# Attention stage: values projected by token and reordered by DMA, mixing in array quarters, the output product of a pair placed behind the next pair's scores

### What is the reference?

```python
h = h + _L0_attn_ref(_layernorm(h, axis=-1), ...)
...
q = _merge_heads(x @ w_q, h)
k, v = jnp.split(x @ w_kv, 2, axis=-1)
...
dots = jnp.einsum('bnie,bnje->bnij', blq, blk)          # local: three buckets of keys
attn = jax.nn.softmax(dots, axis=-1)
local_out = jnp.einsum('bnij,bnje->bnie', attn, blv).reshape(b, lh, t, dh)
...
feats = jnp.concatenate([bq.sum(2), bk.sum(2)], axis=-1)
R = jax.nn.relu(jnp.einsum('bud,bdv->buv', feats, W))
R = jax.nn.softmax(R, axis=-1)
bk_r = jnp.einsum('buv,bvtd->butd', R, bk)
bv_r = jnp.einsum('buv,bvtd->butd', R, bv)
bk2 = jnp.concatenate([bk_r, bk], axis=2)
bv2 = jnp.concatenate([bv_r, bv], axis=2)
dots2 = jnp.einsum('buie,buje->buij', bq, bk2) * dh ** (-0.5)
sink_out = jnp.einsum('buij,buje->buie', softmax(dots2), bv2).reshape(b, sh, t, dh)
...
return out @ w_out + b_out
```

### What does the change do?

Values are no longer turned by TensorE. For two pairs at a time they are projected with the tokens on the partitions (weights as the moving operand, 256 columns wide); SyncE then writes them to memory in DRAM and reads them back in the order of the attention products, or moves them by half or whole buckets between partitions for the local pairs. Mixed values go the same way. Keys are mixed by products of 64 rows, 64 columns and 64 elements; values by four products of 512 elements with the weights spread over two halves. Bucket sums are products of the summed input with the projection weights on TensorE. The output product of a pair comes after the next pair's first two scores, and the attention of a pair after the next pair's projection and mixing. Loops are written out. The second layer norm stands among the steps of the last pair before it and reads x directly.

```diff
@@ tiles
-    v_t = sb("v_t", [P, SEQ + 2 * BK])
-    v_by_t = sb("v_by_t", [P, SEQ])
-    v_bk = sb("v_bk", [P, BK // 2, P])
-    v_tok = [sb(f"v_tok{i}", [P, ST, P]) for i in range(2)]
+    v_two = sb("v_two", [P, 2, ST, P])
+    v_by_tile = [sb(f"v_by_tile{i}", [P, ST, P]) for i in range(2)]
...
+    own_rows = nc.dram_tensor("a_own_rows", (2, SEQ, P), F32, kind="Internal").ap()
+    mixed_rows = nc.dram_tensor("a_mixed_rows", (SEQ, P), F32, kind="Internal").ap()
@@ sync
+        def write_own():
+            for ab in range(2):
+                sp.dma_start(own_rows[ab].rearrange("(p m) c -> p m c", m=ST), v_two[:, ab]).then_inc(v_written, 16)
+        def write_mixed(n):
+            sp.wait_ge(mix_read, n * 8 + 8)
+            sp.dma_start(mixed_rows.rearrange("(p m) c -> p m c", m=ST), v_mixed[:]).then_inc(mixed_written, 16)
+        def read_values(i):
+            by_tile = own_rows[i % 2].rearrange("(t p) c -> p t c", p=P)
+            for half in (slice(0, ST // 2), slice(ST // 2, ST)):
+                sp.dma_start(v_by_tile[0][:, half], by_tile[:, half]).then_inc(v_moved[0], 16)
...
+            if mixes(nxt):
+                sp.wait_ge(v_moved[1], moved_by(i))
+                write_mixed(sort_number(nxt))
+            sp.wait_ge(pv_done, units_before(nxt))
+            if mixes(nxt):
...
+                read_values(nxt)
+                read_mixed(nxt)
+            else:
+                shifted_values(nxt)
@@ tensor
+        def project_values(d):
...
+                for k in range(2):
+                    m = 2 * j + k
+                    for kc in range(DC):
...
+                        mm = passes(ring[:, j % 4, k * D:(k + 1) * D], ys, (wv_hi[:, kc, :], wv_lo[:, kc, :]), kc == 0, kc == DC - 1)
+                mm.then_inc(v_done, 1)
+        def bucket_sums(i):
...
+                    mm = pe.matmul(quad[:, 3, kind * NB:(kind + 1) * NB], w_stage[:, kind, kc * P:(kc + 1) * P], y_sum[:, kc, :],
...
-            for c in range(first, last):
+            for c in range(4):
                 for k in range(4):
...
-                        src = (own_keys, v_t[:, BK:BK + SEQ], v_by_t[:], mixed_t)[c // 4][:, t * P:(t + 1) * P]
-                    tr = pe.transpose(ring[:, bank_of(c), k * P:(k + 1) * P], src, ident[:])
+                    tr = pe.transpose(ring[:, c, k * P:(k + 1) * P], own_keys[:, t * P:(t + 1) * P], ident[:])
...
+        def mix(i):
+            n = sort_number(i)
+            pe.wait_ge(r_two_done, n + 1)
+            for k in range(2):
+                tr = pe.transpose(quad[:, 3, (2 + k) * P:(3 + k) * P], r_two[:, k, :], ident[:])
+            tr.then_inc(r_turned, 1)
+            pe.wait_ge(turned_read, n * 4 + 4)
+            for half in range(2):
+                pe.wait_ge(r_ready, n * 2 + half + 1)
+                for m in range(8):
+                    for h in range(2):
+                        for r in range(2):
+                            rows = slice(h * NB, (h + 1) * NB)
+                            mm = pe.matmul(quad[r * DH:(r + 1) * DH, h * 2 + half, m * NB:(m + 1) * NB],
+                                           k_bk[rows, half * 8 + m, r * DH:(r + 1) * DH], r_t[rows, r * NB:(r + 1) * NB], start=True, stop=True)
+                mm.then_inc(mix_done, 2)
+            pe.wait_ge(v_read, (i // 2) * 8 + 8)
+            for half in range(2):
+                for r in range(2):
+                    pe.wait_ge(mix_read, n * 8 + (half * 2 + r + 1))
+                    mm = pe.matmul(quad[:, r * 2 + half, :].rearrange("p (m c) -> p m c", c=DH), r_wide[:, r].rearrange("p u h -> p (u h)"),
+                                   v_two[:, i % 2, half * 8:half * 8 + 8, r * DH:(r + 1) * DH], start=True, stop=True)
+                    mm.then_inc(mix_done, 1)
...
+        for i in range(N):
+            nxt, local = i + 1, is_local(i)
+            scores(i, 0)
+            scores(i, 1)
+            if i:
+                out(i - 1)
+            if local:
+                scores(i, 2)
+                scores(i, 3)
+            if nxt < N:
+                if nxt % PAIRS == 0:
+                    normalise(nxt // PAIRS)
+                project(nxt, 0)
+                project(nxt, 1)
+            if local and with_values(i):
+                attend(i)
+            if mixes(nxt):
+                bucket_sums(nxt)
+                turn(nxt)
+                logits(nxt)
+            if with_values(i):
+                project_values(nxt // 2)
+            if mixes(nxt):
+                mix(nxt)
+            if not (local and with_values(i)):
+                attend(i)
+        out(N - 1)
@@ vector
-                dve.tensor_copy(x_static[:, g % 2], x32[:, :, bass.ds(b * SEQ + g * G, G)]).then_inc(x_staged, 1)
...
-            def bucket_sums(k):
...
+        for i in range(N):
+            nxt, local = i + 1, is_local(i)
+            less_maximum(i, 0)
+            if i:
+                add_out(i - 1, 0, 4)
+            less_maximum(i, 1)
+            if i:
+                add_out(i - 1, 4, 8)
+            if nxt < N and nxt % PAIRS == 0:
+                normalise(nxt // PAIRS)
+            probabilities(i, 0)
+            if mixes(nxt) and not local:
+                sorting(sort_number(nxt))
+            probabilities(i, 1)
...
+            low_attended(i)
+            if mixes(nxt) and local:
+                sorting(sort_number(nxt))
```

More of the change, by code:

```diff
@@ L718, in attention @@
     proj_read = sem("proj_read")
+    v_done = sem("v_done")
+    v_read = sem("v_read")
+    v_written = sem("v_written")
+    v_moved = [sem(f"v_moved{i}") for i in range(2)]
     sums_done = sem("sums_done")
-    turned = {True: sem("turned_local"), False: sem("turned_sort")}
-    turned_read = {True: sem("turned_read_local"), False: sem("turned_read_sort")}
+    sums_read = sem("sums_read")
+    turned = sem("turned")
+    turned_read = sem("turned_read")
     logits_done = sem("logits_done")
@@ L731, in attention @@
     mix_done = sem("mix_done")
[L732 to L735, removed]
+    mix_read = sem("mix_read")
+    mixed_written = sem("mixed_written")
+    s_done = sem("s_done")
+    s_read = sem("s_read")
     s_masked = sem("s_masked")
[L737 to L746, removed]
+    s_max_done = sem("s_max_done")
+    s_sub_done = sem("s_sub_done")
+    s_exp_done = sem("s_exp_done")
+    s_sum_done = sem("s_sum_done")
+    s_inv_done = sem("s_inv_done")
+    s_norm_done = sem("s_norm_done")
+    p_ready = sem("p_ready")
+    pv_done = sem("pv_done")
     att_hi_ready = sem("att_hi_ready")
@@ L750, in attention, with is_local, sort_number, units_before @@
     x_added = sem("x_added")
+    N = BATCH * PAIRS
     UNITS = {True: 4, False: 2}
     TILES = {True: ST // 4, False: ST // 2}
-    PER = {True: 12, False: 16}
     BLOCKS = {True: 3, False: 2}
     SCALE = {True: 1.0, False: DH ** -0.5}
[L758 to L777, removed]
+    def is_local(i):
+        return i % PAIRS < LOCAL_PAIRS
+    def sort_number(i):
+        return i // PAIRS * SORT_PAIRS + i % PAIRS - LOCAL_PAIRS
+    def units_before(i):
+        return sum(UNITS[is_local(k)] for k in range(i))
+    def mixes(i):
+        return i < N and not is_local(i)
+    def moved_by(i):
+        return 32 * (i + 1)
+    def with_values(i):
+        return i % 2 == 1 and i + 1 < N
     block = ctx.enter_context(nc.Block())
@@ L784, in _ @@
         sp.dma_start(w_stage[:], io["wa"][0]).then_inc(w_loaded, 16)
[L786 to L793, removed]
-            sp.wait_ge(wo_ready, i + 1)
-            sp.dma_start(w_stage[:], io["wa"][(i + 1) % PAIRS]).then_inc(w_loaded, 16)
-        pairs(sp, start, body)
-        sp.wait_ge(w_loaded, 16 * (BATCH * PAIRS + 1))
+        sp.dma_start(wv_stage[:], io["wv"][0]).then_inc(wv_loaded, 16)
@@ new lines, in read_mixed @@
+        def read_mixed(i):
+            sp.wait_ge(mixed_written, (sort_number(i) + 1) * 16)
+            by_tile = mixed_rows.rearrange("(t p) c -> p t c", p=P)
+            for half in (slice(0, ST // 2), slice(ST // 2, ST)):
+                sp.dma_start(v_by_tile[1][:, half], by_tile[:, half]).then_inc(v_moved[1], 16)
+        sp.wait_ge(w_ready, 1)
+        sp.wait_ge(proj_done, 8)
+        sp.dma_start(w_stage[:], io["wa"][1]).then_inc(w_loaded, 16)
+        sp.wait_ge(wv_ready, 1)
+        sp.dma_start(wv_stage[:], io["wv"][1]).then_inc(wv_loaded, 16)
@@ L849, in _, with normalise @@
-        pairs(pool, start, body)
+        pool.memset(v_by_tile[0][:, 0, :], 0.0)
+        pool.memset(v_by_tile[1][:, ST - 1, :], 0.0).then_inc(pads_ready, 1)
+        split_weights(1)
+        split_value_weights(1)
+        for i in range(1, N):
+            if i + 1 < N:
+                split_weights(i + 1)
+            split_out_weights(i)
+            if i % 2 == 0 and i + 2 < N:
+                split_value_weights(i // 2 + 1)
     @block.scalar
     def _(act):
-        def start(b):
+        def normalise(b):
@@ L871, in start, with read_projection @@
```

(292 more changed lines are left out.)

449 lines of the change are left out of this document (156 added, 293 removed).

### What did one profiled run look like?

One profiled execution on the slowest core, in us unless ns is written; L12 is line 12 of the kernel. 1 busy time (PEld: TensorE's weight loads), 2 busy tenths in 40 slices (PEclk: granted clock), 3 DMA queues, 4 the chain that ended last, 5 costly groups with the idle time before them and its releaser, 6 DMA issues. The chain is left out here.

```text
span 3069.2 us, 57261 instructions
## 1 busy us (share of the span) xinstructions
PE 2831.4 (92%) x21302; PEld 2466.4 (80%) x21302; DVE 2000.1 (65%) x3190; ACT 1550.7 (51%) x2565; POOL 659.9 (22%) x526
## 2 busy tenths in 40 slices
PE   5999999999999999968899977899996999999997
PEld 4788888888888888857788766787876888899997
DVE  3577777777777777775767574875766434455452
ACT  1556655555666555645454544445553323355542
POOL 4111111111111111130201100111011154135443
PEclk7999999999999999989999998999997799999998
DMA  6200000000000000000000000000001112134332
GB/s 163 58 11 10 11 10 11 11 10 11 7 10 10 10 10 10 7 14 1 17 9 8 15 8 9 9 9 15 8 15 48 60 37 40 41 98 93 93 90 25
DMA packets 55482, 86.87 MB, mean 28 GB/s; under 512 B 8839, under 2 KB 35310, under 8 KB 55368
## 3 DMA queue, kind: packets, MB, share of 16 engines
q1 hardware_dynamic: 32816, 62.31, 6.7%
q0 software_dynamic: 16560, 16.89, 3.9%
q10 hardware_dynamic: 5992, 6.12, 0.7%
HBM read 62.30 MB, written 28.27 MB: 30 GB/s over the span
## 5 line engine op out<-in xcount | busy, mean ns | idle before, releaser
L309 ACT ACTIVATE t_h<-t_ps_h,t_b 128x512 f32<-128x512 f32 x384 | 265.9, 693 | 475.2 <-issue 389.0
L578 DVE TENSOR_TENSOR t_h_lo<-t_h,t_h_hi 128x512 fp32r<-128x512 f32 x384 | 264.9, 690 | 138.2 <-ACT t_h_hi L310 137.3
L378 PE MATMUL t_ps_h<-t_a_hi,t_w_hi 128*128 128x512 f32 x768 | 314.2, 409 | 12.6 <-ACT t_h_hi L310 10.8
L380 PE MATMUL t_ps_h<-t_a_hi,t_w_lo 128*128 128x512 f32 x768 | 300.7, 392 | 0.0
L378 PE MATMUL t_ps_y<-t_h_hi,t_w_hi 128*128 128x512 f32 x768 | 300.4, 391 | 0.0
L379 PE MATMUL t_ps_h<-t_a_lo,t_w_hi 128*128 128x512 f32 x768 | 300.2, 391 | 0.0
L380 PE MATMUL t_ps_y<-t_h_hi,t_w_lo 128*128 128x512 f32 x768 | 300.0, 391 | 0.0
L379 PE MATMUL t_ps_y<-t_h_lo,t_w_hi 128*128 128x512 f32 x768 | 299.0, 389 | 0.0
L310 ACT ACTIVATE t_h_hi<-t_ps_h,t_b 128x512 fp32r<-128x512 f32 x384 | 264.0, 688 | 0.0
L1688 PE MATMUL e_ps<-e_f_hi,e_w_hi 128*128 (+2 forms) x704 | 252.3, 358 | 0.0
L1690 PE MATMUL e_ps<-e_f_hi,e_w_lo 128*128 (+2 forms) x704 | 249.4, 354 | 0.0
(11 more groups left out here) (273 smaller groups left out, 7019.5 us busy)
## 6 DMA issues: line engine op xcount, KB each, us to landing
e_w_stage<-in_we SPq DMA_DIRECT2D x64, 384.0 KB, 3.1
t_w_stage<-in_wf SPq DMA_DIRECT2D x56, 256.0 KB, 2.6
a_w_stage<-in_wa SPq DMA_DIRECT2D x17, 512.0 KB, 3.5
rows_for<-t_fill ACTq DMA_DIRECT2D x5, 910.0 KB
e_xr<-rows_for SPq DMA_DIRECT2D x7, 650.0 KB
out<-e_ht SPq DMA_DIRECT2D x8, 512.0 KB, 3.2
out<-e_yo POOLq DMA_DIRECT2D x8, 512.0 KB
t_a<-in_wqo SPq DMA_DIRECT2D x6, 512.0 KB, 5.9
```

Of the source, the lines that this page charges most:

```text
L309: act.activation(h32[:, m % 2, :], ps_h[:, m % 2, :], ACT.Relu, bias=b1[:, l, m:m + 1])
L378: pe.matmul(out, lhs[0], rhs[0], start=start, stop=False)
L380: return pe.matmul(out, lhs[1], rhs[0], start=False, stop=stop)
L578: dve.tensor_tensor(h_lo[:, m, :], h32[:, m % 2, :], h_hi[:, m, :].bitcast(F32), ALU.subtract).then_inc(h_lo_ready, 1)
```

### How long did it take before?

| what | value |
|---|---|
| time, median of 3 | 3063.28 us (3060.32 to 3071.69) |
| profiled execution, its own time | 3070.97 us |
| its span in the trace | 3069.2 us |
| mean granted TensorE clock | 0.961 |
| TensorE busy | 2831.4 us, 92% |
| VectorE, ScalarE, GpSimd busy | 2000.1, 1550.7 and 659.9 us |
| VectorE transposes of the probabilities (L1254) | 180.8 us, 160 of 1130 ns |
| all DMA | 86.87 MB, mean 28 GB/s |

### Faster or slower?

The kernel now needs 0.54% more time.

The changed kernel takes 3081.7 us (median of 7, 3077.5 to 3085.68) where the kernel before took 3067.89 us beside it: a ratio of 1.0054, 95% interval 1.0045 to 1.0064. It is slower by half a per cent, 112 us above the forecast of 2970 us.

What follows compares the result with a forecast made beforehand. TensorE was taken to bound the attention stage; 45 us from twelve cycles, 28 us from the local pairs and 20 us around the second normalisation sum to 93 us, giving 2970 us, in 8 of 10 cases between 2890 and 3040.

Steps and rivals of the forecast that it cites:

- Value projection only changes its form: Attention stage: the value projection, 11 us in every second pair, was given no saving or added cost.
- The DMA reorderings have over 30 us and should stay hidden: Attention stage: DMA reorderings have over 30 us until their data are needed, so they should cost no time.
- The four local pairs lose some waits: Local pairs: each loses 48 transposes, 5.6 us, and some waits; 28 us saved for the four.
- TensorE's own work of about 43 us per cycle: Sorted pairs: TensorE's busy time falls from 50.9 to about 43 us, with fewer transposes and cheaper mixing.
- Mixing, forecast at about 4.5 us: Sorted pairs: mixing keys in quarters and values by four wide products takes about 4.5 us, 3 us less.
- Eight us of waits on a cycle: Sorted pairs: the chain of logits, softmax, turned weights and mixing across three engines leaves 8 us of waits per cycle.
- the 3.7 forecast: Sorted pairs: a cycle shortens by 3.7 us to 51.5 us; times 12 is 45 us.
- 48 were forecast: Outside the sorted cycles: 28 us saved in the four local pairs and 20 us around the second normalisation.
- The way to a slower kernel that was named: Sorted pairs: chain or value DMAs leave TensorE waiting over 12 us per pair, clock falls: 3090 us; slower 0.13.

Runs made afterwards that it cites:

- all three costs taken away: The changed kernel with neighbouring columns as sorted-pair weights, values read back after the scores, and queries copied before local pairs' third score: 2974.01 us, ratio 0.9703.

### Why was the prediction wrong?

The main cause: the value projection of the sorted pairs loads every 16th column of y, the normalised input, as weights, and such a load takes 316 ns instead of 187. A projection of 96 matmuls needs 21 us instead of 11.5. With neighbouring columns instead (the values then stand in another order of tokens, so that kernel gives another output) the kernel takes 3025.6 us instead of 3081.7: some 55 us, enough by itself to turn a gain of 1.3% into a loss of 0.5%.

Below, a cycle is the time from one sorted pair's attention products to the next one's, 55.25 us before the change.

- The step that failed: "Value projection only changes its form", that is, the new form was taken to cost nothing beyond the 11 us for two pairs of the old one. Before, the weights were 128 neighbouring columns for 512 moving ones; now there is a load for every 256 moving ones, and for the sorted pairs it is a strided one. With neighbours a matmul's step stays at 0.12 us; with every 16th column it is 0.22 us. Six projections thus cost about 58 us that the sum put at nothing.
- "The DMA reorderings have over 30 us and should stay hidden": no wait for the values shows, but their traffic wasn't free. TensorE stalled ten times among its scores, 18.7 us in all, mostly while values were read back at about 300 GB/s. With the reads begun only after the scores the stalls fell to 1.2 us and the kernel took 3063.8 us, 19 us less. That late instructions were what TensorE lacked is likely but not shown.
- "The four local pairs lose some waits": they got a longer one. ScalarE's program copies the next pair's queries only after the third and fourth scores, and these wait for VectorE's probabilities; TensorE waited 35.5 us there. With that copy moved ahead the kernel took 3052.1 us, 29 us less.
- TensorE's own work of about 43 us per cycle: it was 51.1 us, as much as before the change, and 45.2 us with all three costs taken away. Two terms make up the rest. Mixing, forecast at about 4.5 us, takes 2.09 us for the keys and 3.70 for the values, the latter no less than the 3.69 of before; and the bucket sums, now products on TensorE, take 1.0 us that the sum left out.
- Eight us of waits on a cycle, from the chain of logits, softmax and mixing over three engines: too many. TensorE waited 5.4 us per cycle in one sequence and 6.3 in the other, 4.5 in the first sequence with all three costs taken away.
- With all three edits the kernel takes 2974.0 us, ratio 0.9703. That is near the 2970 us forecast for the change as it stands, but in part by luck. Its cycles are 50.2 us in the mean, 5 us shorter and not the 3.7 forecast; 12 of them make about 61 of the 94 us gained. That leaves about 33 us for the local pairs and the second normalisation (an estimate, by subtraction), where 48 were forecast.
- The way to a slower kernel that was named, TensorE waiting over 12 us per pair on the chain or on the value DMAs with a falling clock, was not the one that came. The longest wait in one of the eight cycles was 8.4 us, at a mean granted clock of 0.93. TensorE was slower while busy, which a list of waits doesn't show.

### What carries over to other kernels?

Price a matmul by its weight load too: look at how far apart the weights' elements lie and at how many moving columns there are to each load. When TensorE's busy time falls less than the work removed, look for a group of instructions with a longer step before looking for a wait. In an engine that works in order, see what each moved step now stands behind. Place bulk DMAs beside long matmuls rather than beside hundreds of very short ones; here that was worth 19 us.

### What did the runs show of the hardware?

- A weight load of 128 fp32r columns takes 187 to 195 ns with its elements 4 or 8 bytes apart, 337 ns at 32 bytes and 316 ns at 64, at the full granted clock. The step of matmuls with 256 moving columns rose with it from 0.12 to 0.22 us.
- The scores read the keys as the moving operand with a stride of 64 elements in both kernels: 256 matmul records in 5.67 us before the change, a step of 22 ns. No run here has the same product with neighbouring elements, so what this stride costs is open.
- Reads of 512-byte packets at 290 to 350 GB/s went along with most of ten stalls of TensorE, 0.8 to 3.5 us each, without any wait that the profile shows. Begun some 6 us later, beside longer matmuls, they caused none there; a stall of 1.2 us stayed behind a stretch of 8 KB writes.
